# A graph network kernel: the adjacency product in Strassen's manner, and the scaling of rows moved to ScalarE

### What does this kernel compute?

```python
h = x
for _ in range(3):
    a_in = einsum('nm,bmd->bnd', adj, h)
    a_out = einsum('nm,bmd->bnd', adj, h)
    av = concatenate([a_in, a_out], axis=-1)
    z = sigmoid(av @ w3_w.T + w3_b + h @ u3_w.T + u3_b)
    r = sigmoid(av @ w4_w.T + w4_b + h @ u3_w.T + u3_b)
    hv = tanh(av @ w5_w.T + w5_b + (r * h) @ u5_w.T + u5_b)
    h = (1.0 - z) * h + z * hv
return layernorm(x + h)
```

### What was edited?

The state and the adjacency are each cut in 2 by 2 blocks, and from the second turn on seven block products replace the eight of before: 56 matmuls instead of 64 in a turn. The adjacency's four sums of blocks (T) are made once, into the space of its low part; the state's four sums (S) are made by VectorE in every turn, in place over the rows that were brought back, and each is split in high and low like the three plain blocks. The products are accumulated in PSUM where they can be, and combined by five additions on VectorE, through sums held in SBUF. Space is found by halving the buffer of the transposed state and by laying sums over old rows of the adjacency; the state finished in a changing turn is now brought back into the same tile as the rows of the coming batch. The order of work on ScalarE, VectorE and SyncE in a turn changes with it. The scaling of rows (units and finished batches) goes from VectorE to ScalarE, with a small shift on VectorE. The test whether the adjacency is 0/1 becomes a product a*(a-1) on VectorE and a sum of absolute values on ScalarE. If that test fails, another form of the product is taken; with these inputs it isn't.

```diff
...
+        def bit_sum(t):
+            act.wait_ge(bits_ready, t + 1)
+            nc.scalar.activation(bit_products[t % 2], bit_products[t % 2], ACT.Abs,
+                                 accum_out=rest_bits[:, t:t + 1]).then_inc(bits_summed, 1)
...
+        def bit_product(t):
+            if t < 2:
+                for g in range(2):
+                    dve.wait_ge(stored[g], 32)
+                    dve.wait_ge(x1_turned_ready, 4)
+            else:
+                dve.wait_ge(bits_summed, t - 1)
+            nc.vector.scalar_tensor_tensor(out=bit_products[t % 2], in0=adj_rows[:, t, :], scalar=1.0, in1=adj_rows[:, t, :],
+                                           op0=ALU.subtract, op1=ALU.mult).then_inc(bits_ready, 1)
         def operands(it):
...
+    SEVEN = ("A11 B11", "S2 T2", "S1 T1", "A12 B21", "S3 T3", "A22 T4", "S4 B22")
+    SUMS = ("U2", "U3", "C22", "C21", "C12")
+    PLAIN, COMBINED = ("A22", "A11", "A12"), ("S1", "S3", "S2", "S4")
+    STATE_PARTS = PLAIN + COMBINED
...
+    SLOT = {"A11": (0, 0), "A12": (0, 1), "A21": (1, 0), "A22": (1, 1), "S1": (1, 1), "S3": (1, 0), "S2": (0, 0), "S4": (0, 1)}
...
                     sp.wait_ge(state_turned, 4 * n - 4 + j + 2)
                 for i in range(ROWS):
-                    src = turned_blocks[SUB * i:SUB * (i + 1), :, j, :]
+                    src = turned_blocks[SUB * i:SUB * (i + 1), :, j % 2, :]
                     dst = to[SUB * j:SUB * (j + 1), :, i, :]
...
         def load_rows(n, b):
-            sp.wait_ge(h_lo_ready, 4 * n + 4)
+            sp.wait_ge(h_lo_ready, parts_ready(n))
+            if n:
+                sp.wait_ge(y_ready, 4 * (finished(*divmod(n, TURNS)) + 1))
             saved(b)
             sp.dma_start(rows[:, :, :], x1[b]).then_inc(rows_loaded, 16)
@@ -1040,21 +1118,19 @@
             n = TURNS * pair + j
             b, coming = finished(pair, j), next_batch(pair, j)
             changing, last = j in (0, TURNS - 1) and coming < BATCHES, n == TURNS * PAIRS - 1
-            if changing:
-                load_rows(n, coming)
             if b is not None and b >= 0:
                 load_residual(b)
-                if b:
-                    sp.wait_ge(y_ready, 4 * b)
-                bring_back(n, landed_rows)
+                sp.wait_ge(h_lo_ready, parts_ready(n))
+                bring_back(n, rows_blocks)
             elif n:
-                sp.wait_ge(h_lo_ready, 4 * n + 4)
+                sp.wait_ge(h_lo_ready, parts_ready(n))
                 bring_back(n, rows_blocks)
             if n == 0:
                 sp.wait_ge(adj_free, 1)
                 set_state(0, 0)
...
+            def seven_products(n):
+                def multiply(which, bank, fresh_bank):
+                    l, r = which.split()
+                    for m in range(GROUP):
+                        for part, v in ((h_hi, 0), (h_lo, 1)):
+                            last = nc.tensor.matmul(lower[bank][:, :], left(part, v, l)[:, m, :], right(r)[:, m, :],
+                                                    start=(fresh_bank and m == 0 and part is h_hi),
+                                                    stop=(m == GROUP - 1 and part is h_lo), skip_group_check=True)
+                    last.then_inc(product_done, 1)
+                pe.wait_ge(h_lo_ready, parts_ready(n))
+                pe.wait_ge(cand_ready, 4 * n - 4 + 1)
+                multiply("A11 B11", 0, True)
+                pe.wait_ge(cand_ready, 4 * n - 4 + 2)
+                pe.wait_ge(mixes_ready, 4)
+                multiply("S2 T2", 1, True)
+                pe.wait_ge(cand_ready, 4 * n - 4 + 3)
+                multiply("S1 T1", 2, True)
+                pe.wait_ge(first_kept, n)
+                multiply("A12 B21", 0, False)
+                pe.wait_ge(sum_ready, summed(n, "U2"))
+                multiply("S3 T3", 1, False)
+                pe.wait_ge(cand_ready, 4 * n - 4 + 4)
+                multiply("A22 T4", 3, True)
+                pe.wait_ge(sum_ready, summed(n, "C22"))
+                multiply("S4 B22", 2, False)
...
+                            pe.wait_ge(r_ready, 4 * n - 4 + q + 1)
+                        pe.wait_ge(hT_lo_ready, 4 * n + 2 * c + 2)
+                        gate(upper[q][:, :], weights(U3, o, hT_hi, hT_lo, half(c)), True, False)
+                for c in range(HALVES):
+                    pe.wait_ge(aT_lo_ready, 4 * n + 3 + c)
+                    for o in range(KC):
+                        gate(upper[2 * c + o][:, :], weights(W3, o, aT_hi, aT_lo, half(c)), False, True).then_inc(z_done, 1)
...
+        def rows_hi(n, inner, coming):
+            if n:
+                act.wait_ge(product_done, product(n, SEVEN[-1]))
+            else:
+                act.wait_ge(adj_done, 4)
+            if inner:
+                act.wait_ge(back_loaded, 256 * n)
+            else:
+                act.wait_ge(rows_loaded, 16 * (coming + 1))
+            for which in PLAIN:
+                nc.scalar.activation(laid(left(h_hi, 0, which), inner), fresh(which, inner), ACT.Copy).then_inc(h_hi_ready, 1)
...
+        def combined_hi(n, inner, parts):
+            for which in parts:
+                act.wait_ge(combined, len(COMBINED) * n + COMBINED.index(which) + 1)
+                nc.scalar.activation(laid(left(h_hi, 0, which), inner), fresh(which, inner), ACT.Copy).then_inc(h_hi_ready, 1)
...
+        def result_scale(b):
+            act.wait_ge(y_shift, b + 1)
+            for t in range(NT):
+                last = nc.scalar.activation(result[:, t, :], result[:, t, :], ACT.Identity, bias=shift[:, t:t + 1], scale=rstd[:, t:t + 1])
+            last.then_inc(y_normal, 1)
...
+            if n == 0:
+                neighbours_hi(n, 0)
                 act.wait_ge(hT_loaded[0], 128)
                 for c in range(HALVES):
                     next_state_hi(n, 0, c)
-            for b, q in units:
-                elu_exp(b, q)
-            neighbours_hi(n, 1)
-            if inner:
-                state_hi(n)
-            elif not last:
-                rows_hi(n, coming)
+                neighbours_hi(n, 1)
+            else:
+                part(elu_exp, 0)
+                first_hi(n)
+                sum_high(n, "C22")
+                part(elu_exp, 1)
+                sum_high(n, "C21")
+                sum_high(n, "C12")
+            if not last:
+                rows_hi(n, inner, coming)
+            part(unit_scale, 0)
             update(n, 0)
+            if not last:
+                combined_hi(n, inner, ("S1", "S3"))
             if inner:
                 act.wait_ge(hT_ready, 4 * n)
             elif not last:
@@ -1325,14 +1510,21 @@
             if not last:
                 next_state_hi(n, s, 0)
             update(n, 1)
+            if not last:
+                combined_hi(n, inner, ("S2", "S4"))
             reset_gate(n, 0)
             reset_parts(n, 0)
+            if not last:
+                next_state_hi(n, s, 1)
+            part(unit_scale, 1)
+            if b is not None:
+                result_scale(b)
             reset_gate(n, 1)
             candidate(n, 0)
             reset_parts(n, 1)
             candidate(n, 1)
             if not last:
...
+        def add_first(n):
+            dve.wait_ge(first_kept, n)
+            dve.wait_ge(product_done, product(n, "S2 T2"))
+            nc.vector.tensor_tensor(partial["U2"], lower[1][:, :], first_product, ALU.add).then_inc(sum_ready, 1)
+        def add_third(n):
+            dve.wait_ge(product_done, product(n, "S3 T3"))
+            nc.vector.tensor_tensor(partial["U3"], lower[1][:, :], first_product, ALU.add).then_inc(sum_ready, 1)
+        def add_product(n, which, bank, to, done):
+            dve.wait_ge(product_done, product(n, done))
+            dve.wait_ge(sum_ready, summed(n, to))
+            nc.vector.tensor_tensor(partial[which], lower[bank][:, :], partial[to], ALU.add).then_inc(sum_ready, 1)
...
+        def parts_lo(n, inner, parts):
+            for which in parts:
+                dve.wait_ge(h_hi_ready, part_ready_at(n, which))
+                nc.vector.tensor_tensor(laid(left(h_lo, 1, which), inner), fresh(which, inner),
+                                        f32(laid(left(h_hi, 0, which), inner)), ALU.subtract).then_inc(h_lo_ready, 1)
+        def combine(n, inner):
+            for which, a_, b_, op in (("S1", "A21", "A22", ALU.add), ("S3", "A21", "A11", ALU.subtract),
+                                      ("S2", "S1", "A11", ALU.subtract), ("S4", "A12", "S2", ALU.subtract)):
+                if which in ("S2", "S4"):
+                    dve.wait_ge(combined, len(COMBINED) * n + COMBINED.index(which))
+                nc.vector.tensor_tensor(fresh(which, inner), fresh(a_, inner), fresh(b_, inner), op).then_inc(combined, 1)
+        def mix_adjacency():
+            dve.wait_ge(shared.turned_hi, shared.uses)
+            dve.wait_ge(shared.mixed_ready, NT * BATCHES)
```

(140 more changed lines are left out.)

138 lines of the change are left out of this document (83 added, 55 removed).

### What did one profiled run look like?

How to read it: one execution, slowest core, us unless ns; L and a number is a source line. 1 busy time by engine, 2 the same in 40 slices (tenths; PEclk the granted TensorE clock), 3 DMA queues, 4 the chain that set the end, 5 groups by cost and what they waited for, 6 DMA issues and landing times.

```text
span 1441.7 us, 19541 instructions
## 1 busy us (share of the span) xinstructions
PE 1400.0 (97%) x7249; PEld 1173.6 (81%) x7249; DVE 1047.8 (73%) x2087; ACT 715.4 (50%) x1124; POOL 46.5 (3%) x45
## 2 busy tenths in 40 slices
PE   7999999999899999999999999999999999999995
PEld 6998899998778777778777778777778777778774
DVE  5799998889647776667776667786666776544666
ACT  5988677877444444433443444343444333443322
POOL 0000000000000000000000000000000000000000
PEclk9999999999999999999999999999999999999998
DMA  6022111111333223343413232433224252001222
GB/s 219 30 88 89 58 46 59 59 45 60 103 73 88 66 59 79 97 118 81 133 49 81 70 106 71 134 97 80 73 74 117 59 146 59 17 13 30 59 55 63
DMA packets 110271, 111.94 MB, mean 78 GB/s; under 512 B 35936, under 2 KB 98144, under 8 KB 108256
## 3 DMA queue, kind: packets, MB, share of 16 engines
q1 hardware_dynamic: 109248, 109.88, 27.0%
q10 hardware_dynamic: 928, 0.79, 0.2%
HBM read 55.06 MB, written 31.46 MB: 60 GB/s over the span
## 4 chain that ended last, share of the span: by engine, by line
PE 86%; DVE 9%; issue 2%; ACT 2%; POOL 0%; POOLq 0%; DVEq 0%; ACTq 0%
PE upper L1140 28%; PE lower L1122 25%; PE lower L1140 18%; PE upper L396 7%; PE upper L353 3%; PE lower L363 2%; DVE logits L615 2%; DVE logits L609 2%; DVE pT_lo L603 1%; ACT logits L486 1%; PE lower L374 1%; PE lower L448 1%; DVE adjT_hi L592 0%; ACT pT_hi L502 0%; PE upper L334 0%
## 5 line engine op out<-in xcount | busy, mean ns | idle before, releaser
L1122 PE MATMUL lower<-adjT_hi,state_hi 128*128 128x512 f32 x768 | 302.7, 394 | 1.8 <-issue 1.8
L1122 PE MATMUL lower<-adjT_hi,state_lo 128*128 128x512 f32 x768 | 302.7, 394 | 0.0
L1415 DVE SCALAR_TENSOR_TENSOR reset<-reset,adj_rows 128x512 f32<-128x512 f32 x96 | 66.4, 692 | 168.6 <-ACT reset L1277 168.6
L1122 PEld LDWEIGHTS lower<-adjT_hi,state_hi 128*128 128x128 f32 x768 | 143.6, 187 | 37.5 <-issue 2.0
L1122 PEld LDWEIGHTS lower<-adjT_hi,state_lo 128*128 128x128 f32 x768 | 143.6, 187 | 35.5
L1241 ACT ACTIVATE aT_hi<-lower 128x512 fp32r<-128x512 f32 x96 | 57.1, 595 | 209.6 <-PE lower L1122 209.6
L1140 PE MATMUL upper<-aT_lo,gate_hi 128*128 128x512 f32 x384 | 151.8, 395 | 0.0
L1140 PE MATMUL upper<-aT_hi,gate_hi 128*128 128x512 f32 x384 | 151.7, 395 | 0.0
L1140 PE MATMUL upper<-aT_hi,gate_lo 128*128 128x512 f32 x384 | 151.7, 395 | 0.0
L1296 ACT ACTIVATE cand<-lower,bias 128x512 f32<-128x512 f32 x96 | 66.1, 689 | 137.8 <-DVE adj_rows L1434 103.7
L1267 ACT ACTIVATE adj_rows<-upper,bias 128x512 f32<-128x512 f32 x96 | 66.1, 688 | 133.1 <-PE upper L1140 130.4
(11 more groups left out here) (147 smaller groups left out, 3182.7 us busy)
## 6 DMA issues: line engine op xcount, KB each, us to landing
state_rows<-late_rows SPq DMA_DIRECT2D x256, 64.0 KB, 2.0
state_rows<-x_rows SPq DMA_DIRECT2D x8, 1024.0 KB, 7.1
adj_rows<-x_turned_rows SPq DMA_DIRECT2D x64, 128.0 KB, 3.4
x_in<-in_x_dram SPq DMA_DIRECT2D x7, 1024.0 KB, 5.6
x_rows<-x_rows SPq DMA_DIRECT2D x7, 1024.0 KB, 6.6
adj_rows<-late_rows SPq DMA_DIRECT2D x112, 64.0 KB, 2.0
out_dram<-x_rows SPq DMA_DIRECT2D x7, 1024.0 KB, 4.5
mixed_rows<-mixed SPq DMA_DIRECT2D x12, 512.0 KB, 2.6
```

What stands on the lines that cost most here:

```text
L1122: last = nc.tensor.matmul(lower[q][:, :], w, m, start=(i == 0), stop=(i == len(prods) - 1))
L1415: nc.vector.scalar_tensor_tensor(out=reset[:, o, :], in0=reset[:, o, :], scalar=1.0, in1=hT[s][:, o, half(c)], op0=ALU.add, op1=ALU.mult). ...
```

### What were the times without the change?

| what | value |
|---|---|
| median of 3 runs | 1443.06 us |
| the profiled execution | 1443.46 us |
| its span | 1441.7 us |
| PE (matmul) busy | 1400.0 us, 97% |
| DVE (VectorE) busy | 1047.8 us, 73% |
| ACT (ScalarE) busy | 715.4 us, 50% |
| POOL (GpSimd) busy | 46.5 us, 3% |
| PE's share of the chain that ended last | 86% |
| granted TensorE clock | 0.993 of full speed |

### What did the forecast say?

TensorE was taken to bound the gated part. Plus 48 us for six changing turns, minus 7 for unit turns, 8 for the last five, 2 for turn 0's neighbour, nothing from attention: about 1474 us, range 1415 to 1500.

### Faster or slower?

Run time went up by 3.5%.

The changed kernel takes 1493.44 us (median of 4 runs, 1488.63 to 1497.38) against 1443.22 us for the kernel before in the same session: a ratio of 1.0346, 95% interval 1.0314 to 1.0378. It is slower by 50 us. The profiled execution spans 1491.2 us against 1441.7 us, 49.5 us more.

A forecast was written before the change was run, and what follows sets the result against it.

The forecast's parts named there:

- The coming rows land about 28 us into a changing turn: Six changing turns: rows load only after the old state returns and is added; 51 us a turn, 48 us more in six.
- ScalarE's place in this: Changing turns: ScalarE waits for the rows ahead of z's tanhs, which TensorE needs at 24 us; rows land at 28 us.
- The scaling moved to ScalarE: Unit turns: moving the scaling off VectorE saves it about 1.6 us, set against 8.2 us of added operations.
- VectorE's twelve added operations: Each turn: three low parts, four sums, five additions at 0.686 us, 8.2 us; VectorE nearly full in unit turns.
- about 1.3 us of waiting: Each of twelve unit turns: second transposes wait for the first eight transfers, ahead of additions the last product needs.
- 1.87 us gained: TensorE's adjacency product: 56 matmuls instead of 64 save 1.87 us a turn.
- the 38 to 41 us of the forecast: VectorE's load in a unit turn: 30 to 34 us before, about 38 to 41 of 41.1 us after.
- Minus 7 us for the unit turns: Twelve unit turns: what is left of the matmul saving after the waiting, 7 us less in total.
- minus 8 us for the last five: Last five turns: 8 us less in total.
- minus 2 us for turn 0's neighbour: The turn beside turn 0: 2 us less.
- 25 us of 43: Best case: 1.87 us less TensorE work over 23 turns is 43 us, giving 1400 us.

### Why was the prediction right, and where it was not?

The forecast was 1474 us, slower, within 1415 to 1500 us; the kernel took 1493.44 us, 50 us more than before.

**The main cause** is six of the 24 turns, those that finish one batch and take up the next: counted from one start of TensorE's adjacency product to the next, they grew from 43.0 to 51.3 us each. That is 49.9 us, the whole of the 49.5 us by which the profiled span grew. Three arrangements that made room for the seven products or came with them feed this, and they also kept the other turns from gaining. With all three undone and the seven products kept, those turns took 41.9 us, the others 41.8 us, and the kernel 1418.55 us, 1.7% faster than before. Undone alone, the shared tile that makes the coming rows wait for the returned state was worth 21 us (1472.31), the halved buffer of the transposed state 29 us (1464.06), and the scaling of rows on ScalarE 18 us (1475.32): together 69 us, and 75 us when undone at once. In the table the unit turns are the twelve in which pieces of the attention's end are done for later batches.

| kernel | time, us | six changing turns, by TensorE | twelve unit turns |
|---|---|---|---|
| before | 1443.22 | 258.2 | 516.2 |
| changed | 1493.44 | 308.0 | 514.2 |
| own tile for the returned state, rows loaded early | 1472.31 | 287.0 | 511.3 |
| second half of the transposed state in its own space | 1464.06 | 295.5 | 501.7 |
| scaling on VectorE again | 1475.32 | 286.3 | 515.6 |
| the first two together | 1448.12 | 278.0 | 501.3 |
| all three | 1418.55 | 251.2 | 501.5 |

The two other pairs were not run, so what each of the three is worth beside only one of the others is not known.

- *The coming rows land about 28 us into a changing turn, ScalarE waits for them ahead of z's tanhs, and the turn takes 51 us, 48 us more in six.* The chain was as forecast: in the first of these turns the rows had landed 27.3 us after TensorE began it, ScalarE had stood idle 11.20 us for them, and the six turns cost 49.9 us. But the rows are only one of the causes: loaded early, with all else kept, they gave back 21 us. The forecast put everything that queues up behind the rows down to them; part of it was the returned state, which itself comes late through the halved buffer, and part the scaling, of which the forecast counted only the gain. That the size came out this close is therefore in part luck.
- *ScalarE's place in this.* That ScalarE's queue is held is real, but its order alone isn't what costs: with z's tanhs put ahead of the rows' high parts in these turns, TensorE's wait turned into one of 5.85 us for the reset product, the six turns took 311 us in place of 308, and the kernel 1500.46 us. VectorE waits for the same rows.
- *The scaling moved to ScalarE is a saving of 1.6 us on VectorE in a unit turn.* This term was priced, but its other side was left out. One scaling of 128x256 takes 587 ns on ScalarE against 408 ns on VectorE, and eight of them, 4.05 us, stand between TensorE's reset gate and its tanhs. In a kernel with the two buffer problems mended, this alone is the difference between 1418.55 and 1448.12 us, nearly all of it in the six changing turns (251.2 against 278.0 us). The Trainium skill, Trainium Architecture — The Big Picture, section "The five engines, in one table", lists simple arithmetic as what ScalarE is not for; the two durations agree in direction.
- *In unit turns VectorE's twelve added operations fill it, and about 1.3 us of waiting remain of the 1.87 us gained.* The waiting was right: a unit turn took 42.62 us, 0.4 less than before, and TensorE's wait before the seventh product was 1.2 us on average (27.0 us in 23 turns). VectorE's load rose by 6.1 us a turn, about the 6.6 priced, but from 30.56 to 36.70 us: the 38 to 41 us of the forecast started too high. The reason was right for the halved buffer and needless for the load: with the second half in its own space the turn fell to 41.79 us under the same load, and in the fastest kernel VectorE is busy 38.9 of 41.9 us while TensorE waits only 0.4 us a turn for it.
- *Minus 7 us for the unit turns, minus 8 us for the last five, minus 2 us for turn 0's neighbour.* This is the step that failed. By TensorE's own starts they measured minus 2.1, plus 0.1 and plus 1.6 us, which is 17 us of the 19 by which the forecast was short. I let the wait vanish where VectorE has room. But the loop is closed without VectorE being full: in the last pair, with VectorE busy only 31 us, three turns took 42.1 to 42.5 us and one 45.5 us at a mean clock of 0.96, from reset product through new state, transposes, eight issues, landing, second transposes and sums to the seventh product and the gates. With the halved buffer undone all four took 41.7 us. Two of the twelve unit turns lost about 2 us each in the same way as the one of 45.5 us. The minus 2 us rested on no row: TensorE began its first turn with seven products 1.6 us later than before.
- *The clock was left out.* TensorE's idle gaps are followed by stretches at 0.50 of full clock: 9 matmuls in 4.00 us. Over the run the granted clock fell from 0.993 to 0.978, and in two of the six changing turns to 0.90; with the three arrangements undone it was 0.992.

### What carries over to other kernels?

Fewer operations on the bounding engine bring their time only if the rest of the loop is shorter than the new turn: here 25 us of 43 were had once it was, and the space and the order of work given up for them cost 75. Count a turn by the bounding engine's own starts: counted by the transfers, the six costly turns looked 5 us cheaper and the others 5 us dearer than they were. When a buffer is halved or shared to make room, follow what then waits for it to be emptied, all round the loop, in each kind of turn; the rare turns (six of 24) can outweigh all the others. Before moving work to an engine that is only half busy, look at which of its instructions the bounding engine waits for, and whether the moved work would stand ahead of them; idle time on the engine that already waits there is free.

### What was unexpected of the hardware?

The cost of TensorE's gaps is more than their length: after 4 us with 1.42 us of work the clock was at 0.50 for the following 5.8 us, and after nine of the twelve waits of 1.85 to 4.00 us in the changing turns the next 12 matmuls, 2.80 us at full clock, took 4.0 to 5.3 us.

Three turns without any change of batch were hit too. They took TensorE 44.65, 44.91 and 45.52 us at a mean granted clock of 0.96, where turns with the same work took 42.5 to 42.6 us. In each of them the eighth transfer was issued late, 5.05, 5.34 and 5.60 us after the first and not the usual 4.5 to 4.6; the wait before the seventh product grew from the usual 1.15 to 1.33 us to 1.80, 2.02 and 2.64 us, and the half rate followed. The longest of the three, its slow issue and its wait (the line has start us, busy us, and the wait in brackets):

```profile
1346.31 1.73 SPq L1080
...
1356.41 2.68 PE L1207 MATMUL lower<-adjT_hi,sums_over_late 128*128 128x512 f32 x8 [2.64 <-DVE neighbour_sums L1596]
```

The median of such an issue is 0.60 us. Why it took 1.73 us is not known, and neither is why the clock falls in one case and not in another: with the scaling back on VectorE, waits of 2.02, 2.12 and 2.37 us at the same place were followed by eight matmuls in the usual 2.13 us.
